# A feed-forward gate as one Silu on ScalarE, the six gates of a batch in three pairs between the scan's decays

## The chip, the cores and the metric

The kernel runs on one NeuronCore of a Trainium2 chip, as one program with five instruction streams: TensorE (PE), VectorE (DVE), ScalarE (ACT), GpSimd (POOL) and SyncE (SP, which only issues transfers here). The metric is the device time of one execution in microseconds. All rows come from one profiled execution.

## The reference, cut to what matters

Four sequences of 256 tokens and width 256 go through four blocks, each added to x:

```
x = x + tanh(g0) * attention(layernorm(x), ctx)
x = x + tanh(g1) * ffn(layernorm(x))
x = x + tanh(g2) * ssm(ctx, z = layernorm(x))
x = x + tanh(g3) * experts(layernorm(x))
```

The change is in the second, the gated feed-forward with 704 inner channels:

```
g = (x @ gate_w.T) * gate_s
u = (x @ up_w.T) * up_s
hdn = silu(g) * u            # silu(g) = g * sigmoid(g) = g/2 * (1 + tanh(g/2))
out = (hdn @ down_w.T) * down_s
```

The third block is a state-space scan over ctx: for 256 channels and 16 states, state = state * exp(delta * A) + delta * u * B, and y = sum over states of state * C. Its recurrence doesn't need x, so it can run beside the first two blocks.

## The kernel before, in words

After a front part (convolution, projections, softplus, and the attention of batch 0) comes a loop that is written out over the four batches b. In it the scan of the third block and the first two blocks of x run side by side. The kernel calls the x-part of a sequence "batch b"; the scan is cut into 64 units, 16 per batch.

A unit k of a batch works on 128 channels by 512 time steps of one state:

- ScalarE, `decay(b, k)` (line 487): exp(delta * A) into one of three PSUM banks. It waits until `times_c` three units back is done.
- VectorE, `scan(b, k)` (line 720): the recurrence in that bank, and at the end of the unit `times_c(b, k)` (line 732), the product with C into one of eight slots.
- TensorE, `add_y(b, k)` (line 1048): four transposing products that add the slot into y.
- GpSimd, `times_b` (line 348): delta*u*B for two units at a time, four pairs ahead. Between its pairs it computes the layernorms' powers (`power`, lines 320 and 323).

The feed-forward's 704 inner channels are six chunks i (the last one of 64). For each chunk:

- TensorE, `gate_up(b, i)` (line 1059): eight products of 128x256 into PSUM bank 6 + i % 2, gate in the left half and up in the right. From i = 2 on it waits until `hidden(b, i - 2)` has read the bank.
- ScalarE, `gate(b, i)` (line 497): one activation.
- VectorE, `hidden(b, i)` (lines 738 and 741): two operations, of which the second writes `hdn`.

When all six are there, TensorE does `down_x2(b)` (line 1068, 24 products), and VectorE adds its result to x in `x2(b)` (line 747) and takes the sums of the next layernorm.

Each engine runs its stream in the written order; the order is set by hand. TensorE's in a batch is: gate_up 0, project, gate_up 1, energy, add_y 0, gate_up 2, add_y 1, gate_up 3, add_y 2, turn_xl, add_y 3, gate_up 4, add_y 4, gate_up 5, add_y 5 and 6, turn_att, add_y 7, mix, add_y 8, down_x2, add_y 9, turn_z(b - 1), add_y 10 and 11, turn_x2, add_y 12 to 15. (`turn_...` transposes four 128x128 blocks; project, energy, turn_xl, turn_att, mix and turn_x2 belong to the attention and the layernorm of batch b + 1, and are absent in the last batch.) turn_z(b - 1) is absent in batch 0.

ScalarE's stream has, between the decays and the gates, the activations that answer these: `copy_qk`, `softmax_exp` (Exp), `copy_xlT` (line 400), `normalise`, `copy_attT` (line 415), `copy_zT(b - 1)` (line 479, between decays 12 and 13), `normed(xl)` and `copy_x2T`; in batch 2 also `save_y` (line 503) after decay 2. At a batch's start it has decay 0, `gate_x(b - 1)` (line 387), which needs a power that GpSimd computes behind its pair for unit 15, then decay 1. VectorE's stream has `row_max` after the scan of unit 3, a reciprocal at unit 6, `x1(b + 1)` (line 659 and sums) at unit 9 and `x2(b)` at unit 13.

ScalarE's functions come in sets; where an activation's function is not in the set that is loaded, an ACT_TABLE_LOAD stands ahead of it. Neither kernel writes these loads: they are put in when the kernel is built.

Of the kernel before, what the change touches and what calls it, by code (L numbers as in the profile page):

```python
# [6 lines left out]
P = 128  # L7
B, S, D = 4, 256, 256
# [6 lines left out]
NI = (INTER + P - 1) // P  # L15
# [23 lines left out]
def build(nc, io, out):  # L39
    f32, b16, u32, i32 = mybir.dt.float32, mybir.dt.bfloat16, mybir.dt.uint32, mybir.dt.int32  # L40
    ALU, ACT, AX = mybir.AluOpType, mybir.ActivationFunctionType, mybir.AxisListType
    ds = bass.ds
    ctx = ExitStack()
    with ctx:
        def sb(name, shape, dt=f32):
            return ctx.enter_context(nc.sbuf_tensor("sb_" + name, shape, dt))

        def sem(name):
            return ctx.enter_context(nc.semaphore(name))
# [5 lines left out]
        bq, bk = sb("bq", [P, 1]), sb("bk", [P, 1])  # L55
        gate_w, up_w = sb("gate_w", [P, DK_F, INTER]), sb("up_w", [P, DK_F, INTER])
        down_w = sb("down_w", [P, NI, D])
        gate_s, up_s, half_gs, both_s = (sb(n, [P, NI]) for n in ("gate_s", "up_s", "half_gs", "both_s"))
        down_s, dsg = sb("down_s", [P, D]), sb("dsg", [P, D])
        in_w = sb("in_w", [P, DI])  # L60
        conv_w, conv_b = sb("conv_w", [P, NC, DC]), sb("conv_b", [P, NC])
# [23 lines left out]
        neg_max, row_sum, row_inv = sb("neg_max", [P, TB]), sb("row_sum", [P, TB]), sb("row_inv", [P, TB])  # L85
        att = sb("att", [P, TB, S])
        attT = sb("attT", [P, TB, S])
        th = sb("th", [P, 2, S])
        ga = sb("ga", [P, 2, S])
        x2T = sb("x2T", [P, DK_F, S])  # L90
        hdn = sb("hdn", [P, NI, S])
# [53 lines left out]
        ps = ctx.enter_context(nc.psum_tensor("ps", [P, 8, 512], f32))  # L145
# [15 lines left out]
        act_step, pool_step = sem("act_step"), sem("pool_step")  # L161
        front_step, attn_step, feed_step, keys_step = (sem(n + "_step") for n in ("front", "attn", "feed", "keys"))
        ld_front2, ld_small2, ld_xp = sem("ld_front2"), sem("ld_small2"), sem("ld_xp")
        ga_scaled, d_ready, top_step = sem("ga_scaled"), sem("d_ready"), sem("top_step")
        dsg_ready, down_w_ready = sem("dsg_ready"), sem("down_w_ready")
        dve_passed, pool_passed = sem("dve_passed"), sem("pool_passed")
        veps_ready, rstd_ready, shift_ready = sem("veps_ready"), sem("rstd_ready"), sem("shift_ready")
# [201 lines left out]
        def _(act):  # L369
# [111 lines left out]
            def decay(b, k):  # L481
                g = b * UNITS + k
                half, state, c = g // (DS * NC), g // NC % DS, g % NC
                if g >= BANKS:

                    act.wait_ge(hc_ready, g - BANKS + 1)
                act.activation(h_ps[:, g % BANKS, :], delta[:, c, half * HT:half * HT + HT], ACT.Exp,  # L487
                               scale=A[:, c * DS + state:c * DS + state + 1]).then_inc(da_ready, 1)

            def gate(b, i):  # L490

                m, s = chunk(i), i % 2
                act.wait_ge(gu_ps, b * NI + i + 1)
                if i >= 2:

                    act.wait_ge(hdn_ready, b * NI + i - 1)
                act.activation(th[0:m, s, :], ps[0:m, 6 + s, 0:S], ACT.Tanh, scale=half_gs[0:m, i:i + 1])\
                    .then_inc(gate_act, 1)

            def save_y():  # L500
                act.wait_ge(y_added, HB * UNITS)
                for i in range(HB):
                    act.copy(y_half[:, i], yT_ps[:, i]).then_inc(y_saved, 1)

            for b in range(B):
                more = b < B - 1
                decay(b, 0)
                if b:
                    gate_x(b - 1, b * 2 + 2)
                decay(b, 1)  # L510
                if more:
                    normed(xl, (b + 1) * TB, 1, xl_ready)
                decay(b, 2)
                if b == HB:
                    save_y()
                gate(b, 0)
                decay(b, 3)
                if more:
                    copy_qk(b + 1)
                gate(b, 1)  # L520
                decay(b, 4)
                gate(b, 2)
                decay(b, 5)
                if more:
                    softmax_exp(b + 1)
                gate(b, 3)
                decay(b, 6)
                if more:
                    copy_xlT(b + 1)
                decay(b, 7)  # L530
                gate(b, 4)
                decay(b, 8)
                if more:
                    normalise(b + 1)
                gate(b, 5)
                decay(b, 9)
                if more:
                    copy_attT(b + 1)
                decay(b, 10)
                decay(b, 11)  # L540
                decay(b, 12)
                if b:
                    copy_zT(b - 1)
                decay(b, 13)
                if more:
                    normed(xl, (b + 1) * TB, b * 2 + 3, xl2_ready)
                decay(b, 14)
                if more:
                    copy_x2T(b + 1)
                decay(b, 15)  # L550
# [46 lines left out]
        def _(dve):  # L597
            front = Steps()
# [70 lines left out]
            dve.wait_ge(consts_ready, 1)  # L669
            for c in range(NC):  # L670
                dve.tensor_scalar(ident_d[:, c, :], ident[:, :], Dp[:, c:c + 1], None, ALU.mult).then_inc(d_ready, 1)
            dve.tensor_scalar(half_gs[:, :], gate_s[:, :], 0.5, None, ALU.mult).then_inc(front_step, front.one())
            dve.wait_ge(front_step, front.now())
            dve.tensor_tensor(both_s[:, :], half_gs[:, :], up_s[:, :], ALU.mult).then_inc(front_step, front.one())
            dve.wait_ge(gains_ready, 1)
            dve.tensor_scalar(dsg[:, :], down_s[:, :], gains[:, 2:3], None, ALU.mult).then_inc(dsg_ready, 1)

# [57 lines left out]
            def hidden(b, i):  # L735
                m, s = chunk(i), i % 2
                dve.wait_ge(gate_act, b * NI + i + 1)
                dve.scalar_tensor_tensor(ga[0:m, s, :], th[0:m, s, :], 1.0, ps[0:m, 6 + s, 0:S], ALU.add, ALU.mult)\
                   .then_inc(ga_scaled, 1)
                dve.wait_ge(ga_scaled, b * NI + i + 1)  # L740
                dve.scalar_tensor_tensor(hdn[0:m, i, :], ps[0:m, 6 + s, S:2 * S], both_s[0:m, i:i + 1], ga[0:m, s, :],  # L741
                                         ALU.mult, ALU.mult).then_inc(hdn_ready, 1)

            def x2(b):
# [7 lines left out]
            for b in range(B):  # L752
                more = b < B - 1
                if more:
                    attn.begin(b + 1)
                for k in range(UNITS):
                    scan(b, k)
                    if k == 1:
                        hidden(b, 0)
                    if k == 2:  # L760
                        hidden(b, 1)
                    if k == 3 and more:
                        row_max(b + 1)
                    if k == 4:
                        hidden(b, 2)
                    if k == 5:
                        hidden(b, 3)
                    if k == 6 and more:
                        normalise(b + 1)
                    if k == 7:  # L770
                        hidden(b, 4)
                    if k == 8:
                        hidden(b, 5)
                    if k == 9 and more:
                        x1(b + 1)
                        attn.end()
                    if k == 13:
                        x2(b)
                    times_c(b, k)

# [485 lines left out]
```

## Time and profile before

| what | value |
|---|---|
| median of 3 runs | 426.33 us (426.18 to 427.79) |
| the profiled execution | 425.77 us, span 424.0 us |
| the batch loop, first to last scan | 55.7 to 225.6 us |
| VectorE busy | 319.5 us, 75% of the span |
| TensorE busy | 339.2 us, 80% |
| ScalarE busy | 147.8 us, 35% |
| GpSimd busy | 102.9 us, 24% |
| VectorE busy in 53.4 to 214.0 us | 142.32 of 160.6 us |
| ScalarE busy in 53.4 to 214.0 us | 73.83 of 160.6 us |

The shares are averages over the whole span. Which engine sets the pace of the loop is seen in the engine's own timeline there: whether one instruction starts as soon as the one before has ended, and what ended the pauses.

### The profile page before, as it was taken

The page shows a single profiled execution, that of the slowest core. Times are in us where ns is not written, and L with a number is a line of the kernel's source. Part 1 is how long each engine was busy: PE and PEld are TensorE (multiplying, and loading weights), DVE is VectorE, ACT ScalarE, POOL GpSimd, SP SyncE. Part 2 cuts the span into 40 slices and gives each one's busy share as a digit, 9 for nine tenths or more (in the row PEclk, how much of TensorE's full clock was granted, in tenths as well). Part 3 has the DMA queues.
Part 4 walks back from the last instruction along what each step waited for, and adds up shares of the span by engine and source line. Part 5 has one row for each costly group of instructions (what it writes and reads, how often), then busy time and mean ns, then how long its engine had stood idle before and what let it go on. Part 6 is the DMA issues. An engine that isn't in the chain of part 4 may idle for free. (4 is left out here: it accounts for less than half of the span.)

```text
span 424.0 us, 6291 instructions
## 1 busy us (share of the span) xinstructions
PE 339.2 (80%) x2216; PEld 271.8 (64%) x2216; DVE 319.5 (75%) x804; ACT 147.8 (35%) x258; POOL 102.9 (24%) x75
## 2 busy tenths in 40 slices
PE   5654688949984899588663697989978999999797
PEld 1213575637763686466442586878867889988696
DVE  3935879996999599979958379739993987698720
ACT  2558566235624654434324244201421114212200
POOL 5050196354445544545200600000000000000000
PEclk9865589977998699969795599999996999999989
DMA  8596044232323222222100001010200021002100
GB/s 223 193 377 235 2 137 136 96 103 73 120 78 113 64 102 99 99 100 82 42 1 0 2 0 39 2 39 0 64 16 22 2 62 26 11 0 62 39 2 25
DMA packets 21098, 30.62 MB, mean 72 GB/s; under 512 B 3097, under 2 KB 11377, under 8 KB 20817
## 3 DMA queue, kind: packets, MB, share of 16 engines
q1 hardware_dynamic: 17376, 25.11, 19.1%
q10 hardware_dynamic: 3456, 5.04, 3.5%
q8 instruction: 14, 0.23, 0.2%
q0 software_dynamic: 240, 0.16, 0.2%
q14 instruction: 12, 0.09, 0.1%
HBM read 25.97 MB, written 1.18 MB: 64 GB/s over the span
## 5 line engine op out<-in xcount | busy, mean ns | idle before, releaser
L348 POOL TENSOR_TENSOR sb_arena<-sb_du,sb_arena 128x1024 f32<-128x1024 f32 x32 | 75.2, 2357 | 76.7 <-DVE ps L720 71.5
L720 DVE TENSOR_TENSOR_SCAN ps<-ps,sb_arena 128x512 f32<-128x512 f32 x64 | 78.2, 1222 | 13.7 <-ACT ps L487 11.3
L1048 PE MATMUL ps<-sb_ident,sb_arena 128*128 128x128 f32 x256 | 46.0, 312 | 23.0 <-DVE sb_arena L732 22.9
L1180 PE MATMUL ps<-sb_e_up,sb_arena 128*128 128x256 f32 x256 | 57.1, 382 | 0.8 <-DVE sb_arena L811 0.8
L1160 PE MATMUL ps<-sb_arena,sb_e_down 128*128 128x256 f32 x256 | 56.0, 379 | 0.1
L487 ACT ACTIVATE ps<-sb_delta,sb_A 128x512 f32<-128x512 f32 x64 | 43.7, 687 | 35.0 <-DVE sb_arena L732 32.4
L1048 PEld LDWEIGHTS ps<-sb_ident,sb_arena 128*128 128x128 f32 x256 | 32.7, 157 | 35.7 <-DVE sb_arena L732 32.7
L1180 PEld LDWEIGHTS ps<-sb_e_up,sb_arena 128*128 128x128 f32 x256 | 48.1, 190 | 7.9 <-DVE sb_arena L811 1.0
L1160 PEld LDWEIGHTS ps<-sb_arena,sb_e_down 128*128 128x128 f32 x256 | 48.6, 190 | 6.9 <-ACT sb_du L570 0.3
L732 DVE TENSOR_TENSOR sb_arena<-ps,sb_arena 128x512 f32<-128x512 f32 x64 | 43.9, 686 | 2.6
L811 DVE TENSOR_TENSOR sb_arena<-sb_arena,ps 128x2048 f32<-128x2048 f32 x8 | 18.3, 2286 | 30.5 <-PE ps L1172 30.5
L576 ACT ACTIVATE sb_arena<-ps 128x512 f32<-128x512 f32 x32 | 19.1, 597 | 55.8 <-PE ps L1160 55.7
L1172 PE MATMUL ps<-sb_arena 128*128 128x64 bf16 x768 | 27.6, 203 | 11.3 <-DMA sb_arena<-sb_arena 8.8
L1172 PEld LDWEIGHTS ps<-sb_arena 128*128 128x128 bf16 x768 | 27.0, 105 | 12.8 <-issue 7.5
L1059 PE MATMUL ps<-sb_x2T,sb_gate_w 128*128 128x256 f32 (+1 forms) x96 | 29.4, 435 | 3.2 <-DVE sb_hdn L741 2.0
L958 PE MATMUL ps<-sb_ident,sb_xl 128*128 128x128 f32 x48 | 9.2, 325 | 25.6 <-ACT sb_xl L387 25.0
L1059 PE MATMUL ps<-sb_x2T,sb_up_w 128*128 128x256 f32 (+1 forms) x96 | 28.1, 420 | 0.0
L1068 PE MATMUL ps<-sb_down_w,sb_hdn 128*128 128x256 f32 (+1 forms) x96 | 25.9, 418 | 0.0
L320 POOL TENSOR_TENSOR sb_rstd<-sb_veps,sb_minus_half 128x2 f32<-128x2 f32 (+2 forms) x11 | 10.5, 952 | 63.2 <-DVE sb_veps L623 63.2
L958 PEld LDWEIGHTS ps<-sb_ident,sb_xl 128*128 128x128 f32 x48 | 6.4, 163 | 28.3 <-issue 22.4
L570 ACT COPY sb_du<-ps 128x512 f32<-128x512 f32 x16 | 9.0, 587 | 43.8 <-PE ps L1134 43.8
L1059 PEld LDWEIGHTS ps<-sb_x2T,sb_gate_w 128*128 128x128 f32 (+1 forms) x96 | 18.4, 210 | 7.8 <-DVE sb_hdn L741 3.9
(141 smaller groups left out, 481.7 us busy)
## 6 DMA issues: line engine op xcount, KB each, us to landing
sb_arena<-bc_scratch SPq DMA_DIRECT2D x64, 256.0 KB, 3.4
sb_arena<-sb_arena SPq DMA_DIRECT2D x32, 96.0 KB, 2.2
sb_e_down<-e_downT ACTq DMA_DIRECT2D x1, 2048.0 KB, 9.3
sb_e_up<-e_up ACTq DMA_DIRECT2D x1, 2048.0 KB, 15.7
sb_x<-x SPq DMA_DIRECT2D x1, 1024.0 KB, 8.0
out<-sb_delta SPq DMA_DIRECT2D x8, 128.0 KB, 1.7
sb_gate_w<-gate_wT SPq DMA_DIRECT2D x1, 704.0 KB, 7.7
sb_up_w<-up_wT SPq DMA_DIRECT2D x1, 704.0 KB, 9.1
```

The costliest lines, as they stand in the source:

```text
L348: pool.tensor_tensor(dBu[:, slot], du[:, :, half * HT:half * HT + HT], bbc[:, slot, :].unsqueeze(1).to_broadcast([P, NC, HT]), ALU.mult).t ...
L487: act.activation(h_ps[:, g % BANKS, :], delta[:, c, half * HT:half * HT + HT], ACT.Exp, scale=A[:, c * DS + state:c * DS + state + 1]).the ...
L576: act.activation(GT[:, 2 * n:2 * n + 2, :], ps[:, 5 + n % 2, :].rearrange("p (r t) -> p r t", r=2), ACT.Silu).then_inc(g_ready, 1)
L720: dve.tensor_tensor_scan(h_ps[:, g % BANKS, :], h_ps[:, g % BANKS, :], dBu[:, g // NC % STATES, g % NC, :], 0.0, ALU.mult, ALU.add).then_i ...
L732: dve.tensor_tensor(hc[:, g % SLOTS, :], h_ps[:, g % BANKS, :], cbc[:, state % STATES, :], ALU.mult)\
L811: dve.tensor_tensor(mine, mine, W_ps.rearrange("p j g r -> p r g j"), ALU.mult)\
L1048: last = pe.matmul(yT_ps[:, t // TB, t % TB, c * P:c * P + P], hc[:, g % SLOTS, t * P:t * P + P], ident[:, :], is_transpose=True, start=Fa ...
L1059: last = pe.matmul(ps[0:m, 6 + s, n * S:n * S + S], w[:, k, i * P:i * P + m], x2T[:, k, :], start=(k == 0), stop=(k == DK_F - 1))
L1068: last = pe.matmul(down_ps_v[:, t, :], hdn[0:m, i, t * P:t * P + P], down_w[0:m, i, :], start=(i == 0), stop=(i == NI - 1))
L1160: last = pe.matmul(ps[:, 5 + n % 2, r * S:r * S + S], e_down[:, k, row * NK:row * NK + NK], xnT[:, k, :], start=(k == 0), stop=(k == DK_F ...
L1172: last = pe.matmul(W_ps[:, j], Y[:, s, j, :], XW[:, s, q, :, j], start=(q == 0), stop=(q == PARTS - 1))
L1180: last = pe.matmul(out_ps[s], GT[:, r, s * P:s * P + P], e_up[:, r, :], start=(r == 0), stop=(r == ROWS - 1))
```

## The change

The gate becomes one Silu with the scale gate_s, and the first of VectorE's two operations in `hidden` goes, with the tile `th` and the two small products in the front that made its scales. On ScalarE the gates stand in pairs: gates 0 and 1 after decay 3 and copy_qk, gates 2 and 3 after decay 6 and copy_xlT, gates 4 and 5 after decay 9. On VectorE, `hidden` 0 to 5 move from units 1, 2, 4, 5, 7, 8 to units 3, 4, 6, 7, 9, 10, `x1` from unit 9 to 11, and `x2` from unit 13 to 14. TensorE's, GpSimd's and SyncE's streams are as they were.

```diff
-                act.activation(th[0:m, s, :], ps[0:m, 6 + s, 0:S], ACT.Tanh, scale=half_gs[0:m, i:i + 1])\
+                act.activation(ga[0:m, s, :], ps[0:m, 6 + s, 0:S], ACT.Silu, scale=gate_s[0:m, i:i + 1])\
                     .then_inc(gate_act, 1)
...
                 decay(b, 2)
                 if b == HB:
                     save_y()
+                decay(b, 3)
+                if more:
+                    copy_qk(b + 1)
                 gate(b, 0)
-                decay(b, 3)
-                if more:
-                    copy_qk(b + 1)
                 gate(b, 1)
                 decay(b, 4)
+                decay(b, 5)
+                if more:
+                    softmax_exp(b + 1)
+                decay(b, 6)
+                if more:
+                    copy_xlT(b + 1)
                 gate(b, 2)
-                decay(b, 5)
-                if more:
-                    softmax_exp(b + 1)
                 gate(b, 3)
-                decay(b, 6)
-                if more:
-                    copy_xlT(b + 1)
                 decay(b, 7)
+                decay(b, 8)
+                if more:
+                    normalise(b + 1)
+                decay(b, 9)
                 gate(b, 4)
-                decay(b, 8)
-                if more:
-                    normalise(b + 1)
                 gate(b, 5)
-                decay(b, 9)
                 if more:
                     copy_attT(b + 1)
                 decay(b, 10)
...
-            dve.tensor_scalar(half_gs[:, :], gate_s[:, :], 0.5, None, ALU.mult).then_inc(front_step, front.one())
-            dve.wait_ge(front_step, front.now())
-            dve.tensor_tensor(both_s[:, :], half_gs[:, :], up_s[:, :], ALU.mult).then_inc(front_step, front.one())
...
                 dve.wait_ge(gate_act, b * NI + i + 1)
-                dve.scalar_tensor_tensor(ga[0:m, s, :], th[0:m, s, :], 1.0, ps[0:m, 6 + s, 0:S], ALU.add, ALU.mult)\
-                   .then_inc(ga_scaled, 1)
-                dve.wait_ge(ga_scaled, b * NI + i + 1)
-                dve.scalar_tensor_tensor(hdn[0:m, i, :], ps[0:m, 6 + s, S:2 * S], both_s[0:m, i:i + 1], ga[0:m, s, :],
+                dve.scalar_tensor_tensor(hdn[0:m, i, :], ps[0:m, 6 + s, S:2 * S], up_s[0:m, i:i + 1], ga[0:m, s, :],
                                          ALU.mult, ALU.mult).then_inc(hdn_ready, 1)
```

## Rows read from the trace of the kernel before

**Rows 1.** Timeline: start us, us, engine, line, out<-in, count, [idle before <-releaser]. VectorE, batch marks.

```profile
57.65 1.22 DVE L720 TENSOR_TENSOR_SCAN ps<-ps,sb_arena 128x512 f32<-128x512 f32 x1
...
100.10 1.23 DVE L720 TENSOR_TENSOR_SCAN ps<-ps,sb_arena 128x512 f32<-128x512 f32 x1 [2.54 <-ACT ps L487]
...
143.40 1.23 DVE L720 TENSOR_TENSOR_SCAN ps<-ps,sb_arena 128x512 f32<-128x512 f32 x1 [2.54 <-ACT ps L487]
...
187.68 1.23 DVE L720 TENSOR_TENSOR_SCAN ps<-ps,sb_arena 128x512 f32<-128x512 f32 x1 [2.55 <-ACT ps L487]
...
218.38 1.23 DVE L720 TENSOR_TENSOR_SCAN ps<-ps,sb_arena 128x512 f32<-128x512 f32 x1 [3.66 <-ACT ps L487]
```

**Rows 2.** Timeline of VectorE: units with and without a hidden, and x1.

```profile
93.63 1.22 DVE L720 TENSOR_TENSOR_SCAN ps<-ps,sb_arena 128x512 f32<-128x512 f32 x1
94.94 0.69 DVE L732 TENSOR_TENSOR sb_arena<-ps,sb_arena 128x512 f32<-128x512 f32 x1
...
103.55 1.22 DVE L720 TENSOR_TENSOR_SCAN ps<-ps,sb_arena 128x512 f32<-128x512 f32 x1
104.68 0.41 DVE L738 SCALAR_TENSOR_TENSOR sb_ga<-sb_th,ps 128x256 f32<-128x256 f32 x1
105.12 0.48 DVE L741 SCALAR_TENSOR_TENSOR sb_hdn<-ps,sb_both_s,sb_ga 128x256 f32<-128x256 f32 x1
105.52 0.68 DVE L732 TENSOR_TENSOR sb_arena<-ps,sb_arena 128x512 f32<-128x512 f32 x1
106.11 1.22 DVE L720 TENSOR_TENSOR_SCAN ps<-ps,sb_arena 128x512 f32<-128x512 f32 x1
...
107.83 0.68 DVE L732 TENSOR_TENSOR sb_arena<-ps,sb_arena 128x512 f32<-128x512 f32 x1
...
121.76 0.72 DVE L659 SCALAR_TENSOR_TENSOR sb_x<-ps,sb_gains,sb_x 128x512 f32<-128x512 f32 x1
...
124.34 0.68 DVE L732 TENSOR_TENSOR sb_arena<-ps,sb_arena 128x512 f32<-128x512 f32 x1
```

**Rows 3.** Timeline of ScalarE in the front part and after the loop: table loads.

```profile
28.05 1.28 ACT L451 ACT_TABLE_LOAD   x1
29.35 1.06 ACT L451 ACTIVATE sb_arena<-sb_arena 128x1024 f32<-128x1024 f32 x1
...
224.25 1.28 ACT L554 ACT_TABLE_LOAD   x1
```

**Rows 4.** Timeline of ScalarE in the loop.

```profile
128.24 0.59 ACT L479 COPY sb_u<-ps 128x512 f32<-128x512 f32 x1 [2.50 <-PE ps L958]
128.72 0.70 ACT L487 ACTIVATE ps<-sb_delta,sb_A 128x512 f32<-128x512 f32 x1
...
144.91 1.05 ACT L503 COPY sb_arena<-ps 128x512 f32<-128x512 f32 x2
...
146.84 0.47 ACT L404 ACTIVATE sb_qT<-ps,sb_bq 128x256 f32<-128x256 f32 x1
...
147.55 0.47 ACT L497 ACTIVATE sb_th<-ps,sb_half_gs 128x256 f32<-128x256 f32 x1
```

**Rows 5.** Timeline of TensorE in batch 1 (last row: in batch 3).

```profile
96.60 1.91 PE L1059 MATMUL ps<-sb_x2T,sb_gate_w 128*128 128x256 f32 x4
...
107.02 1.03 PE L1059 MATMUL ps<-sb_x2T,sb_gate_w 128*128 128x256 f32 x4
...
108.75 0.60 PE L1048 MATMUL ps<-sb_ident,sb_arena 128*128 128x128 f32 x4
109.18 0.60 PE L958 MATMUL ps<-sb_ident,sb_xl 128*128 128x128 f32 x4
...
121.25 5.93 PE L1068 MATMUL ps<-sb_down_w,sb_hdn 128*128 128x256 f32 x24
...
207.99 8.11 PE L1068 MATMUL ps<-sb_down_w,sb_hdn 128*128 128x256 f32 x24
```

**Rows 6.** Timeline of VectorE in the front part, behind the two removed products.

```profile
30.44 0.69 DVE L680 TENSOR_SCALAR sb_arena<-sb_arena 128x1024 f32<-128x1024 f32 x1 [5.93 <-ACT sb_arena L451]
```

More of the change, by code:

```diff
@@ L57, in build @@
         down_w = sb("down_w", [P, NI, D])
-        gate_s, up_s, half_gs, both_s = (sb(n, [P, NI]) for n in ("gate_s", "up_s", "half_gs", "both_s"))
+        gate_s, up_s = sb("gate_s", [P, NI]), sb("up_s", [P, NI])
         down_s, dsg = sb("down_s", [P, D]), sb("dsg", [P, D])
@@ L87, in build @@
         attT = sb("attT", [P, TB, S])
-        th = sb("th", [P, 2, S])
         ga = sb("ga", [P, 2, S])
@@ L163, in build @@
         ld_front2, ld_small2, ld_xp = sem("ld_front2"), sem("ld_small2"), sem("ld_xp")
-        ga_scaled, d_ready, top_step = sem("ga_scaled"), sem("d_ready"), sem("top_step")
+        d_ready, top_step = sem("d_ready"), sem("top_step")
         dsg_ready, down_w_ready = sem("dsg_ready"), sem("down_w_ready")
@@ L515, in _ @@
                     save_y()
-                gate(b, 0)
                 decay(b, 3)
@@ L519, in _ @@
                     copy_qk(b + 1)
+                gate(b, 0)
                 gate(b, 1)
                 decay(b, 4)
-                gate(b, 2)
                 decay(b, 5)
@@ L525, in _ @@
                     softmax_exp(b + 1)
-                gate(b, 3)
                 decay(b, 6)
@@ L529, in _ @@
                     copy_xlT(b + 1)
+                gate(b, 2)
+                gate(b, 3)
                 decay(b, 7)
-                gate(b, 4)
                 decay(b, 8)
@@ L534, in _ @@
                     normalise(b + 1)
+                decay(b, 9)
+                gate(b, 4)
                 gate(b, 5)
-                decay(b, 9)
                 if more:
@@ L757, in _ @@
                     scan(b, k)
-                    if k == 1:
+                    if k == 3:
                         hidden(b, 0)
-                    if k == 2:
+                    if k == 4:
                         hidden(b, 1)
@@ L763, in _ @@
                         row_max(b + 1)
-                    if k == 4:
+                    if k == 6:
                         hidden(b, 2)
-                    if k == 5:
+                    if k == 7:
                         hidden(b, 3)
@@ L769, in _ @@
                         normalise(b + 1)
-                    if k == 7:
+                    if k == 9:
                         hidden(b, 4)
-                    if k == 8:
+                    if k == 10:
                         hidden(b, 5)
-                    if k == 9 and more:
+                    if k == 11 and more:
                         x1(b + 1)
                         attn.end()
-                    if k == 13:
+                    if k == 14:
                         x2(b)
```

## The prediction, made before the changed kernel ran

> **What bounds the kernel now.** I read the busy shares first, then the waits of the batch loop, then VectorE's timeline there. In the loop VectorE sets the pace: a unit's scan, its times_c and the next scan stand without a gap, and the only pauses of note are at the batch marks, where the second scan of a batch waits 2.5 us for a decay [rows 1]. So the reader is to see two things: VectorE's period, and how late ScalarE may be before a scan waits.
>
> The period [rows 2]. Scan to times_c is 1.31 (94.94 - 93.63), times_c to the next scan 0.59 (106.11 - 105.52; I use 0.60): a plain unit is 1.91. A unit with a hidden is 2.57: scan, 1.13 to the first operation, 0.44 to the second, 0.40 to times_c, 0.60. row_max makes scan to times_c 1.72. x1 takes 2.58 from its start to times_c, and x2 I take as 2.61 from the same timeline's pattern (product, then the same sums). Scan 1 of batches 0 to 3 starts at 57.65, 100.10, 143.40 and 187.68: batches of 42.45, 43.30 and 44.28, and in batch 3 scan 13 is 30.70 behind scan 1 [rows 1].
>
> **The change part by part.** All times below count from scan 1 of a batch.
>
> *VectorE loses the first operation of hidden.* A hidden unit becomes 1.13 + 0.40 + 0.60 = 2.13, 0.44 less. hidden 0 now shares unit 3 with row_max (1.13 + 0.40 + 0.58 + 0.60 = 2.71) and hidden 2 shares unit 6 with the reciprocal (2.31). Unstalled, a batch is then: units 1 and 2 3.82, unit 3 2.71, unit 4 2.13, unit 5 1.91, unit 6 2.31, unit 7 2.13, unit 8 1.91, units 9 and 10 4.26, unit 11 with x1 4.31, units 12 and 13 3.82, unit 14 with x2 4.34: scan 15 starts at 33.65. The hand-over to the next batch doesn't change: in batch 0 scan 15 starts at 93.63 and scan 1 at 100.10 [rows 1, 2], 6.47 later, through GpSimd's pair and power and gate_x, which wait for scan 15. x2 at unit 14 is still ahead of them. Sum 40.12, against 42.45: a gain of 2.33. In batches 1 and 2, where the first gate came late for hidden 0 before, it is 3.18 and 4.16.
>
> *ScalarE gains table loads.* After Tanh and Silu the first Exp has a load (28.05), and after the loop's Exps the last Silu has one (224.25) [rows 3]: Exp and Silu aren't in one set. So a pair of gates costs two loads, 24 in all. One is 1.28, and the Exp behind it starts 0.02 after its end; neighbours that overlapped by 0.1 no longer do, so I put 1.30. 31 us in a loop where ScalarE idles 87 looks hidden; it depends on where they stand, and so I follow each pair to the decay behind it. Decay k may start after times_c(k - 3), so ScalarE has about two units of slack, 3.8 us less its 0.69.
>
> Pair 1 (behind decay 3 and copy_qk). Batch 1: decay 1 ends just ahead of scan 1, normed xl and decay 2 end at 1.56 (save_y, the next one in batch 2, starts at +1.51 [rows 1, 4]), decay 3 at 2.17, copy_qk (0.71 from its start to the gate's [rows 4], 0.82 to its end) at 2.93. Load 4.23, gate 0 4.71, gate 1 5.08, load 6.38, decay 4 7.08. Scan 4 would be at 3.82 + 2.71 = 6.53: a stall of 0.58. In batch 0 decay 3 ends at 0.8, so none. In batch 2 save_y takes 1.05, 0.95 of it net: a stall of 1.55.
>
> Pair 2 (behind decay 6 and copy_xlT). copy_xlT needs TensorE's turn_xl, and TensorE has gate_up 3 and add_y 2 ahead of it in order; gate_up 3 waits for hidden 1, now at unit 4 and not 2. From hidden 1's end (batch 0: scan 4 6.53 + 1.13 + 0.48 = 8.14): gate_up 3 1.83 (1.73 from 107.02 to 108.75, 0.1 for a start after a wait), add_y 2 0.43, turn_xl 0.60 [rows 5], copy_xlT 0.59 [rows 4], to 11.69; load, gates 2 and 3 (0.47 and 0.37), load, decay 7 0.69: 15.86. Scan 7 would be at 12.88: a stall of 3.0 (part of it at hidden 2, which waits for gate 2). ScalarE is idle from the end of decay 6, at 7.9, until turn_xl. Before, both gates and decay 6 stood ahead of copy_xlT, and nothing waited for it.
>
> Pair 3 (behind decay 9, copy_attT behind it). Scan 7 at 15.89, hidden 3 ends at 17.50, gate_up 5 until 19.43, add_y 5 and 6 0.88, turn_att 0.60, copy_attT 0.62, at 21.53; load, decay 10: 23.53. Scan 10 would be at 15.89 + 2.13 + 1.91 + 2.13 = 22.06: a stall of 1.5. The load ahead of gate 4 is hidden.
>
> down_x2 starts when hidden 5 is done, at 1.67 behind scan 10. In batches with turn_z decay 13 waits behind copy_zT, which waits for down_x2: from its start to the end of decay 13 it was 128.72 + 0.70 - 121.25 = 8.17 [rows 4, 5]. So decay 13 ends at scan 10 + 9.84, and scan 13 would be at scan 10 + 2.13 + 4.31 + 1.91 = 8.35: a stall of 1.5 in batches 1 and 2. x1 at unit 11 is no later than mix (done near 23.8), and decays 14 and 15 stay in time by 0.3 and 3 us.
>
> Batch 3 has no attention: gates 0 and 1 follow decay 3 at once, decay 4 is there at 5.4 against 5.95, decay 7 at 11.9 against 12.1, decay 10 at 18.1 against 18.3: no stall by 0.2 to 0.5. Scan 10 is at 18.29, scan 13 at 28.16 and not 30.70. Before, the down_x2 ran 8.11 us there, 2.18 above the other [rows 5]; if it does so again, scan 13 is at 30.3. x2 is a unit later, and the last gate_x, load and Silu hang on it: -1.3 to +0.9 in all; I take -1.0, as TensorE is busier just before.
>
> *The front.* Two products of 128x6 go; behind them VectorE idles 5.93 us [rows 6]. Nothing.
>
> *Silu for Tanh.* The front's Silu and Tanh come from ScalarE at the same length per element; bound: 0.47 a gate [rows 4] as before, or 0.1 more, which in pair 2 is 0.2 a batch.
>
> **The sum.** Batch 0: 40.12 + 3.0 + 1.5 - 42.45 = +2.2. Batch 1: 40.12 + 0.6 + 3.0 + 1.5 + 1.5 - 43.30 = +3.4. Batch 2: the same with 1.55, less 44.28: +3.4. Batch 3: -1.0. Together +8.0 us: the profiled execution 425.8 becomes 433.8, and the median, 0.56 above it, 434.3. The expert part behind the loop is shifted and not changed.
>
> *A rule against this.* The rows say 24 loads of 1.30. The Trainium skill ("ScalarE: Activation LUTs", section on table sets as the hidden batching unit) says to group activations by set and to do all of one before switching; this kernel can't group further, because a batch's gates need its own layernorm. The same page, on what ACT_TABLE_LOAD costs, adds a drain of 1.38 us to each switch, 2.66 in all, which over 24 would be 64 us of ScalarE where the rows give 31. The row disagrees: the Exp starts 0.02 behind the load [rows 3].
>
> **Rivals.**
> (a) *Faster: the switches cost nothing on the path.* Place: the two loads of pair 2 and the one behind copy_attT. If Silu and Exp could share a set, stalls 2 and 3 are 0.4 and 0.2, and the gains are 1.7, 1.1, 2.1 and 1.0: -5.9, 420.4. It decides below about 0.65 us a load, since three loads lie on the path in each of three batches. For it: ScalarE's idle 87 us, and that Tanh needed no load behind Silu. Against: the loads of rows 3. 0.08, other ways of being faster (a decay chain shorter than I read) included.
> (b) *TensorE at its lower clock.* It now waits for hidden 1, 2 and 3 two units later in each batch. A gate half takes 1.91 at the lower clock and 1.03 at the higher (1.2 and 2.4 GHz) [rows 5]. Chain 2 would grow by 1.7 for gate_up 3 and 0.6 for the rest, chain 3 by 1.7 and 1.0, down_x2 by 2.2: about 7 a batch. At half of that in three batches +10.8: 445. For it: gaps of 1 to 2.9 us between gate_ups. Against: by the durations above TensorE is still busy for some seven tenths of this stretch. 0.14.
> (c) *A switch costs twice the load*, because the engine empties first (the drain of that page). From rows: another 1.3 a load puts 2.6 on stall 2, 1.3 on stall 3 and 1.8 to 2.6 on stall 1, and batch 3 loses about 5: +24, 458. Against: rows 3. 0.04.
> (d) *A wash.* If copy_xlT's chain is 2 us shorter than I read (add_y and the turn overtaken by nothing, gate_up 3 fed earlier), stalls 2 and gains cancel: 426 to 429. 0.07.
> The forecast itself, 430.5 to 438.5, has 0.67.
>
> **Numbers.** A change of 0.5%, 2.1 us, is about what a measurement of this kernel tells from none. Faster: 0.08. Same: 0.05. Slower: 0.87. The range 429.5 to 443 leaves out (a), (c), most of (d) and the upper part of (b).
>
> **What would show each step.** ScalarE: 24 loads of 1.28 at the gates and decays, busy time up by about 31. VectorE: 24 operations fewer in the loop, a wait for gate 2 of about 1.8 and at scan 7 of about 1.2 in batches 0 to 2, a wait at scan 10 of 1.5, at scan 4 of 0.6 and 1.6 in batches 1 and 2, at scan 13 of 1.5 there. Scan 1 of the batches at 57.6, 102.3, 149.0, 196.7. TensorE: gate_up 3 directly behind hidden 1. I am wrong if ScalarE waits for VectorE ahead of decay 7, if scan 7 doesn't wait, or if TensorE's gate halves take 1.9 in mid-batch.

## The result, and the profile after

The changed kernel takes 437.12 us (median of 4 runs, 436.9 to 439.11), the kernel before 427.06 in the same comparison: a ratio of 1.0234, 95% interval 1.0203 to 1.0265. It is slower by 10.1 us; the prediction had 434.3, 8.0 slower. A second set of runs (below) gave 1.0203 (1.0144 to 1.0261). The profiled execution took 437.19 us, its span is 435.4. In the experiments below, the run with copy_xlT moved had one slow execution, the profiled one (431.65 us, where the five others took 422.31 to 427.69, median 424.89): its ratio leaves that one out, and of its profile only batches 0 to 2 are read.

First the busy times, and of the costliest groups the scan and the decay, with the same two groups of before behind them (line, engine, operation, out<-in, count | busy, mean ns | idle before and its releaser):

```profile
span 435.4 us, 6289 instructions
PE 340.5 (78%) x2216; PEld 272.9 (63%) x2216; DVE 309.5 (71%) x778; ACT 177.6 (41%) x282; POOL 102.9 (24%) x75
...
L716 DVE TENSOR_TENSOR_SCAN ps<-ps,sb_arena 128x512 f32<-128x512 f32 x64 | 78.3, 1223 | 27.8 <-ACT ps L486 25.3
...
L486 ACT ACTIVATE ps<-sb_delta,sb_A 128x512 f32<-128x512 f32 x64 | 41.9, 681 | 5.1 <-DVE sb_arena L728 2.5
```

```profile
L720 DVE TENSOR_TENSOR_SCAN ps<-ps,sb_arena 128x512 f32<-128x512 f32 x64 | 78.2, 1222 | 13.7 <-ACT ps L487 11.3
L487 ACT ACTIVATE ps<-sb_delta,sb_A 128x512 f32<-128x512 f32 x64 | 43.7, 687 | 35.0 <-DVE sb_arena L732 32.4
```

The table loads that are new, on ScalarE:

```profile
L496 ACT ACT_TABLE_LOAD x12 | 15.4, 1283 | 0.2
L486 ACT ACT_TABLE_LOAD x12 | 15.4, 1283 | 0.2
```

VectorE does 10.0 us less (319.5 before), ScalarE 29.8 us more (147.8 before), of which 30.8 are 24 loads. Both changes of work are as the diff says. What made the kernel slower is in the other column: the scans waited 25.3 us for decays, where they waited 11.3 before. ScalarE, which waited 32.4 us for VectorE ahead of its decays before, now does so for 2.5.

VectorE's timeline, all rows at a batch mark or behind a pause, as [rows 1] of before:

```profile
61.13 1.22 DVE L716 TENSOR_TENSOR_SCAN ps<-ps,sb_arena 128x512 f32<-128x512 f32 x1
...
105.99 1.23 DVE L716 TENSOR_TENSOR_SCAN ps<-ps,sb_arena 128x512 f32<-128x512 f32 x1 [2.53 <-ACT ps L486]
...
113.11 1.23 DVE L716 TENSOR_TENSOR_SCAN ps<-ps,sb_arena 128x512 f32<-128x512 f32 x1 [0.48 <-ACT ps L486]
...
120.07 0.48 DVE L734 SCALAR_TENSOR_TENSOR sb_hdn<-ps,sb_up_s,sb_ga 128x256 f32<-128x256 f32 x1 [1.71 <-ACT sb_ga L496]
...
122.43 1.23 DVE L716 TENSOR_TENSOR_SCAN ps<-ps,sb_arena 128x512 f32<-128x512 f32 x1 [1.22 <-ACT ps L486]
...
130.63 1.23 DVE L716 TENSOR_TENSOR_SCAN ps<-ps,sb_arena 128x512 f32<-128x512 f32 x1 [1.98 <-ACT ps L486]
...
140.58 1.23 DVE L716 TENSOR_TENSOR_SCAN ps<-ps,sb_arena 128x512 f32<-128x512 f32 x1 [1.52 <-ACT ps L486]
...
152.99 1.23 DVE L716 TENSOR_TENSOR_SCAN ps<-ps,sb_arena 128x512 f32<-128x512 f32 x1 [2.54 <-ACT ps L486]
...
200.88 1.23 DVE L716 TENSOR_TENSOR_SCAN ps<-ps,sb_arena 128x512 f32<-128x512 f32 x1 [2.54 <-ACT ps L486]
...
229.29 1.23 DVE L716 TENSOR_TENSOR_SCAN ps<-ps,sb_arena 128x512 f32<-128x512 f32 x1 [3.92 <-ACT ps L486]
```

The reader is to see that batch 1 (from 105.99) has five pauses that batch 1 of before had not: at scan 4 (113.11), at hidden 2 (120.07), at scans 7, 10 and 13 (122.43, 130.63, 140.58). The pause at each batch mark is the one that was there.

ScalarE's timeline where the largest of them is made, and TensorE's beside it:

```profile
114.52 0.68 ACT L486 ACTIVATE ps<-sb_delta,sb_A 128x512 f32<-128x512 f32 x1
117.66 0.58 ACT L399 COPY sb_xlT<-ps 128x512 f32<-128x512 f32 x1 [2.46 <-PE ps L951]
118.27 1.28 ACT L496 ACT_TABLE_LOAD   x1
119.56 0.84 ACT L496 ACTIVATE sb_ga<-ps,sb_gate_s 128x256 f32<-128x256 f32 x2
120.42 1.28 ACT L486 ACT_TABLE_LOAD   x1
121.71 1.30 ACT L486 ACTIVATE ps<-sb_delta,sb_A 128x512 f32<-128x512 f32 x2
```

```profile
114.76 1.13 PE L1052 MATMUL ps<-sb_x2T,sb_gate_w 128*128 128x256 f32 x4 [0.84 <-DVE sb_hdn L734]
115.73 1.03 PE L1052 MATMUL ps<-sb_x2T,sb_up_w 128*128 128x256 f32 x4
116.59 0.60 PE L1041 MATMUL ps<-sb_ident,sb_arena 128*128 128x128 f32 x4
117.03 0.60 PE L951 MATMUL ps<-sb_ident,sb_xl 128*128 128x128 f32 x4
...
120.61 2.08 PE L1052 MATMUL ps<-sb_x2T,sb_gate_w 128*128 128x256 f32 x4 [2.54 <-DVE sb_hdn L734]
122.47 1.72 PE L1052 MATMUL ps<-sb_x2T,sb_up_w 128*128 128x256 f32 x4
```

gate_up 3 starts when hidden 1 is done (114.25 + 0.46), add_y 2 and turn_xl follow, and only then copy_xlT, a load, two gates, a load and decay 7. ScalarE sat idle for 2.46 us in front of the copy with gate 2's input (gate_up 2, done near 113.5) long there, and then had 4.05 us of work between the copy's start and decay 7's.

Where the 11.4 us between the two profiled spans lie, by the starts of the same scans:

| stretch | before | after | difference | predicted |
|---|---|---|---|---|
| start to scan 1 of batch 0 | 57.65 | 61.13 | +3.48 | 0 |
| batch 0 | 42.45 | 44.86 | +2.41 | +2.2 |
| batch 1 | 43.30 | 47.00 | +3.70 | +3.4 |
| batch 2 | 44.28 | 47.89 | +3.61 | +3.4 |
| batch 3 from scan 1 to scan 13 | 30.70 | 28.41 | -2.29 | -2.5 |
| from there to the first expert layernorm (234.68, 246.95) | 16.30 | 17.66 | +1.36 | +1.5 |
| the rest | 189.3 | 188.5 | -0.9 | 0 |

### The profile page after: what moved, and what is told of

Read it like the earlier page. It is cut to its first block, busy times and chain, and to the rows that moved or that the text cites. A ratio compares the mean times of both kernels' runs of the same rounds, so it can differ in the third digit from the quotient of the medians.

```text
span 435.4 us, 6289 instructions
## 1 busy us (share of the span) xinstructions
PE 340.5 (78%) x2216; PEld 272.9 (63%) x2216; DVE 309.5 (71%) x778; ACT 177.6 (41%) x282; POOL 102.9 (24%) x75
## 3 DMA queue, kind: packets, MB, share of 16 engines
HBM read 25.97 MB, written 1.18 MB: 62 GB/s over the span
## 4 chain that ended last, share of the span: by engine, by line
PE 29%; DVE 13%; issue 4%; ACT 2%; DMA 2%; SPq 1%; POOL 0%; DVEq 0%; ACTq 0%; POOLq 0%
PE ps L1173 10%; PE ps L1153 6%; PE ps L1165 6%; PE ps L1127 2%; PE ps L1140 2%; DVE sb_arena L902 2%; DMA sb_arena<-sb_arena 2%; PE ps L1061 1%; SPq L281 1%; DVE sb_arena L804 1%; DVE sb_top L816 1%; PE ps L1052 1%; DVE ps L716 1%; DVE sb_topi L821 1%; DVE sb_arena L910 1%
## 5 line engine op out<-in xcount | busy, mean ns | idle before, releaser
L716 DVE TENSOR_TENSOR_SCAN ps<-ps,sb_arena 128x512 f32<-128x512 f32 x64 | 78.3, 1223 | 27.8 <-ACT ps L486 25.3
L1173 PE MATMUL ps<-sb_e_up,sb_arena 128*128 128x256 f32 x256 | 57.1, 382 | 0.8 <-DVE sb_arena L804 0.8
L1041 PE MATMUL ps<-sb_ident,sb_arena 128*128 128x128 f32 x256 | 40.1, 292 | 20.2 <-DVE sb_arena L728 20.2
L1041 PEld LDWEIGHTS ps<-sb_ident,sb_arena 128*128 128x128 f32 x256 | 31.1, 148 | 28.2 <-DVE sb_arena L728 22.9
L1052 PE MATMUL ps<-sb_x2T,sb_gate_w 128*128 128x256 f32 (+1 forms) x96 | 32.6, 472 | 16.6 <-DVE sb_hdn L734 15.8
L486 ACT ACTIVATE ps<-sb_delta,sb_A 128x512 f32<-128x512 f32 x64 | 41.9, 681 | 5.1 <-DVE sb_arena L728 2.5
L1165 PEld LDWEIGHTS ps<-sb_arena 128*128 128x128 bf16 x768 | 27.1, 105 | 12.4 <-issue 7.5
L1052 PEld LDWEIGHTS ps<-sb_x2T,sb_gate_w 128*128 128x128 f32 (+1 forms) x96 | 19.8, 225 | 23.3 <-DVE sb_hdn L734 18.7
L1052 PE MATMUL ps<-sb_x2T,sb_up_w 128*128 128x256 f32 (+1 forms) x96 | 30.4, 448 | 0.0
L1061 PE MATMUL ps<-sb_down_w,sb_hdn 128*128 128x256 f32 (+1 forms) x96 | 24.1, 396 | 5.9 <-DVE sb_hdn L734 5.9
L1052 PEld LDWEIGHTS ps<-sb_x2T,sb_up_w 128*128 128x128 f32 (+1 forms) x96 | 21.5, 224 | 5.1
L1061 PEld LDWEIGHTS ps<-sb_down_w,sb_hdn 128*128 128x128 f32 (+1 forms) x96 | 16.9, 189 | 12.5 <-DVE sb_hdn L734 6.8
```

Source lines behind the costliest of these rows:

```text
L716: dve.tensor_tensor_scan(h_ps[:, g % BANKS, :], h_ps[:, g % BANKS, :], dBu[:, g // NC % STATES, g % NC, :], 0.0, ALU.mult, ALU.add).then_i ...
L1041: last = pe.matmul(yT_ps[:, t // TB, t % TB, c * P:c * P + P], hc[:, g % SLOTS, t * P:t * P + P], ident[:, :], is_transpose=True, start=Fa ...
L1052: last = pe.matmul(ps[0:m, 6 + s, n * S:n * S + S], w[:, k, i * P:i * P + m], x2T[:, k, :], start=(k == 0), stop=(k == DK_F - 1))
L1061: last = pe.matmul(down_ps_v[:, t, :], hdn[0:m, i, t * P:t * P + P], down_w[0:m, i, :], start=(i == 0), stop=(i == NI - 1))
L1165: last = pe.matmul(W_ps[:, j], Y[:, s, j, :], XW[:, s, q, :, j], start=(q == 0), stop=(q == PARTS - 1))
L1173: last = pe.matmul(out_ps[s], GT[:, r, s * P:s * P + P], e_up[:, r, :], start=(r == 0), stop=(r == ROWS - 1))
```

## The experiments

Each run is compared with runs of the kernel before on the same chip. Since the start of the first scan wanders (see the front, below), the column "loop" is the time from scan 1 of batch 0 to scan 13 of batch 3 in the run's profile, which is free of it: 160.7 before, 168.2 after.

| run | median us | ratio to before, 95% | first scan at | batches 0, 1, 2 | batch 3, scan 1 to 13 | loop |
|---|---|---|---|---|---|---|
| changed kernel again | 435.60 | 1.0203 (1.0144 to 1.0261) | 55.1 | 44.91, 46.53, 47.83 | 28.42 | 167.7 |
| Tanh for Silu | 423.07 | 0.9877 (0.9831 to 0.9923) | 59.7 | 41.47, 42.01, 43.02 | 28.37 | 154.9 |
| order alone | 432.73 | 1.0108 (1.0063 to 1.0152) | 56.3 | 42.82, 44.43, 44.49 | 32.64 | 164.4 |
| product alone | 417.61 | 0.9768 (0.9716 to 0.9821) | 58.9 | 39.64, 40.53, 42.85 | 25.31 | 148.3 |
| copy_xlT moved | 426.20 | 0.9936 (0.9880 to 0.9993) | 57.1 | 42.38, 43.61, 45.47 | 31.70 | 163.2 |
| copy_zT moved | 431.59 | 1.0063 (1.0036 to 1.0091) | 59.1 | 44.87, 45.28, 46.41 | 24.42 | 161.0 |
| three moves | 417.79 | 0.9779 (0.9723 to 0.9835) | 56.0 | 41.23, 40.80, 42.79 | 25.97 | 150.8 |
| three moves again | 417.68 | 0.9765 (0.9727 to 0.9803) | 57.9 | 40.16, 40.81, 41.77 | 24.41 | 147.2 |
| before, copy_zT moved | 424.22 | 0.9895 (0.9842 to 0.9948) | 57.4 | 42.45, 43.30, 45.33 | 26.94 | 158.0 |
| three moves, Tanh | 411.95 | 0.9601 (0.9565 to 0.9637) | 58.3 | 39.65, 39.60, 39.63 | 24.14 | 143.0 |
| three moves, hidden 1 earlier | 417.84 | 0.9763 (0.9727 to 0.9799) | 54.5 | 41.31, 40.81, 41.77 | 24.62 | 148.5 |

**Are the loads on the path?** The changed kernel with Tanh for Silu:

```diff
-                act.activation(ga[0:m, s, :], ps[0:m, 6 + s, 0:S], ACT.Silu, scale=gate_s[0:m, i:i + 1])\
+                act.activation(ga[0:m, s, :], ps[0:m, 6 + s, 0:S], ACT.Tanh, scale=gate_s[0:m, i:i + 1])\
```

> The changed kernel with Tanh in place of Silu and nothing else: no table loads in the loop, same order, same VectorE work (the gate is then wrong in value). Theory (two loads lie on the path behind copy_xlT and one behind copy_attT): the waits of VectorE at hidden 2 and scan 7 shrink from 2.9 to about 0.5 a batch, at scan 10 from 2.0 to about 0.1; scan 13 still waits 1.5 in batches 1 and 2; about 422. Rival (the order alone does it, the loads are hidden by ScalarE's idle time): within 2 us of the changed kernel, 435 to 439. Rival (a load costs more than its row): below 415.

423.07 against 435.60, and 12.8 to 13.3 us less in the loop. The first theory had 422. The loads aren't hidden: 24 of them cost 13 of their 31 us. The wait at scan 7 is gone, and at hidden 2 0.30 to 1.35 are left with no load in the way, from copy_xlT's place and a late TensorE ahead of it (in batch 0 the halves of gate_up 2 took 2.07 and 1.73, at the lower clock); at scan 10 it is 0.28, at scan 13 1.52 as before.

**What does the order alone cost?** The changed kernel's order with the arithmetic of before (Tanh with half_gs into th, both operations of VectorE, and the scales both_s and half_gs from the front; the lines of the gate and of VectorE's first operation are shown):

```diff
-                act.activation(ga[0:m, s, :], ps[0:m, 6 + s, 0:S], ACT.Silu, scale=gate_s[0:m, i:i + 1])\
+                act.activation(th[0:m, s, :], ps[0:m, 6 + s, 0:S], ACT.Tanh, scale=half_gs[0:m, i:i + 1])\
...
+                dve.scalar_tensor_tensor(ga[0:m, s, :], th[0:m, s, :], 1.0, ps[0:m, 6 + s, 0:S], ALU.add, ALU.mult)\
+                   .then_inc(ga_scaled, 1)
```

> The changed kernel's order of all engines with the arithmetic of before: Tanh, and both operations of VectorE, no table loads. Theory: the order alone costs little, since VectorE's period hides the moved gates: +0.5, +1.1, +0.1 and 0 us in the four batches, about 428.5, with a wait at scan 13 of about 1.5 in batches 1 and 2. Rival (the order costs the 10 us): 435 to 438.

432.73, between the two expectations. Batches 0 to 2 are as the theory had them (+0.4, +1.1, +0.2). Batch 3, where the theory had 0, was 1.9 us longer, and the timeline of TensorE there says why:

```profile
195.94 2.08 PE L1059 MATMUL ps<-sb_x2T,sb_gate_w 128*128 128x256 f32 x4 [4.17 <-DVE sb_hdn L741]
197.81 1.72 PE L1059 MATMUL ps<-sb_x2T,sb_up_w 128*128 128x256 f32 x4
...
212.63 7.72 PE L1068 MATMUL ps<-sb_down_w,sb_hdn 128*128 128x256 f32 x24 [3.21 <-DVE sb_hdn L741]
```

With hidden 5 at unit 10, down_x2 starts 22.65 us behind the batch's scan 1, where it started at 20.31 before (207.99 - 187.68). That is 2.3 later, and it takes 0.4 less than the 8.11 of [rows 5]; copy_zT and decay 13 wait for it (5.61 us at scan 13, 3.66 before). TensorE idles 3.2 us ahead of it, and it took 7.72 where it took 6.03 in the other batches, so it was long here, as it was in before's profile. The order alone thus costs 3.7 us in the loop.

**What is VectorE's operation worth?** The kernel before without the first operation:

```diff
-                dve.scalar_tensor_tensor(ga[0:m, s, :], th[0:m, s, :], 1.0, ps[0:m, 6 + s, 0:S], ALU.add, ALU.mult)\
-                   .then_inc(ga_scaled, 1)
-                dve.wait_ge(ga_scaled, b * NI + i + 1)
-                dve.scalar_tensor_tensor(hdn[0:m, i, :], ps[0:m, 6 + s, S:2 * S], both_s[0:m, i:i + 1], ga[0:m, s, :],
+                dve.scalar_tensor_tensor(hdn[0:m, i, :], ps[0:m, 6 + s, S:2 * S], both_s[0:m, i:i + 1], th[0:m, s, :],
                                          ALU.mult, ALU.mult).then_inc(hdn_ready, 1)
```

> The kernel before with the first of VectorE's two operations of hidden left out (the gate is then tanh alone): no other change. Theory (VectorE sets the pace of the loop): 24 times 0.44 us less, 416 to 417, batches of 39.8, 40.7 and 41.6. Rival (something else sets the pace as soon as VectorE has less to do): 421 to 427.

417.61, 10.9 less than before, which confirms that VectorE sets the pace. Batches 0 and 1 lost 2.8 each, six times 0.46. Batch 2 lost only 1.4 (x1 waited 0.62 us there for TensorE's mix, and hidden 2 0.34 for its gate) and batch 3 5.4: its down_x2 took 5.93 and not the 8.11 of [rows 5]. So three parts make up the change: about -12.4 in the loop for the product, +3.7 for the order, +13 for the loads, against +7.4 measured. These add to +4.3: each was taken against another kernel, and down_x2 in batch 3 took 8.11, 7.72, 5.93 and 6.03 us in the profiles used. Taken one after the other along the three kernels (order alone, then Tanh for Silu, then the changed kernel) they add up by themselves: +3.7 for the order, -9.5 for the product within it (164.4 to 154.9, of which 1.7 is down_x2), +13.3 for the loads.

**The front.** The changed kernel once more:

> The changed kernel once more, for the front part: in its first profile the first scan started 3.5 us later than in the profile of before, and only two products of 128x6 differ there. Theory (when the input transfers land varies from run to run): the first scan starts anywhere between 55.5 and 59.5, in this kernel as in the three others, and the time of the loop from scan 1 of batch 0 to scan 13 of batch 3 is 168.2 again. Rival (the change delays the front): 59.2 here, 55.7 in the kernel with before's front. Time 436 to 438.

The first scan starts at 55.10 in this profile, and at 54.5 to 59.7 over the thirteen profiles of this case, with either version of the front (59.2 in the changed kernel's first profile, 58.9 in the run with the product left out, which has before's two small products). The loop took 167.7. The rows that differ between the first profiles are TensorE's first project and a later projection; before, after and after again:

```profile
12.00 0.70 PE L971 MATMUL ps<-sb_ctxT,sb_wqT 128*128 128x256 f32 x2 [2.29 <-DMA sb_bk<-bk]
...
25.77 1.98 PE L1017 MATMUL ps<-sb_xdbl,sb_dt_w 8*128 8x512 f32 x4 [0.67 <-ACT sb_xdbl L433]
```

```profile
13.79 0.70 PE L964 MATMUL ps<-sb_ctxT,sb_wqT 128*128 128x256 f32 x2 [4.00 <-DMA sb_bk<-bk]
...
28.00 3.77 PE L1010 MATMUL ps<-sb_xdbl,sb_dt_w 8*128 8x512 f32 x4 [0.67 <-ACT sb_xdbl L432]
```

```profile
11.92 0.70 PE L964 MATMUL ps<-sb_ctxT,sb_wqT 128*128 128x256 f32 x2 [1.10 <-DMA sb_bk<-bk]
...
24.86 1.98 PE L1010 MATMUL ps<-sb_xdbl,sb_dt_w 8*128 8x512 f32 x4 [0.67 <-ACT sb_xdbl L432]
```

The first project, released by a bias of half a kilobyte (bk), started 1.8 us later in the changed kernel's first profile, and a projection took twice as long. The granted clock was 0.50 in that projection of the first profile of after and 1.00 in before's. The 3.5 us in front of the loop are spread between runs: the changed kernel itself came without them the second time.

**Chain 2 alone.** The changed kernel with copy_xlT behind decay 7:

```diff
                 decay(b, 6)
-                if more:
-                    copy_xlT(b + 1)
                 gate(b, 2)
                 gate(b, 3)
                 decay(b, 7)
+                if more:
+                    copy_xlT(b + 1)
```

> The changed kernel with one move on ScalarE: copy_xlT(b + 1) from ahead of gates 2 and 3 to behind decay 7. Theory (gates 2 and 3 and their two loads stood in line behind a copy that waits for gate_up 3, add_y 2 and turn_xl on TensorE): ScalarE then does the load and gate 2 while TensorE still works on gate_up 3; decay 7 is there 12.7 us after scan 1, scan 7 wants it at 12.9, so the waits at hidden 2 and scan 7 (2.9 a batch) go in batches 0 to 2: 8.8 us less, about 428 where the changed kernel has 437. Rival (the two loads by themselves are too long for ScalarE's slack of 3 us): the wait moves to scan 7 and stays above 2; 434 to 437.

426.20, by the ratios 2.6 to 2.9% or 11 to 12 us below the changed kernel's two sets; batches 0 to 2 of the profile are 8.3 us shorter than in its first, against 8.8 by the theory. The wait at hidden 2 is gone in all batches and that at scan 7 too, but for 1.05 and 1.01 in batches 0 and 2, where gate_up 3 was late for gate 3 (in batch 0 it stood behind a gate_up 2 whose up half took 1.91 us, at the lower clock). The rival's wait of over 2 us didn't come: what was too long was the line of copy, loads and gates, not the loads.

**The wait for down_x2.** The changed kernel with copy_zT behind decay 14:

```diff
-                if b:
-                    copy_zT(b - 1)
                 decay(b, 13)
                 if more:
                     normed(xl, (b + 1) * TB, b * 2 + 3, xl2_ready)
                 decay(b, 14)
+                if b:
+                    copy_zT(b - 1)
```

> The changed kernel with one move on ScalarE: copy_zT(b - 1) from ahead of decay 13 to behind decay 14. Theory (decay 13 waits behind it for down_x2): the waits at scan 13 go, 1.5 in batches 1 and 2 and 3.9 in batch 3: 6.9 us less, about 430. Rival (x2 at unit 14 waits for down_x2 just as long): 434 to 437, with a wait of VectorE for line 1061.

431.59. Scan 13 waits in no batch: -1.7, -1.5 and -4.0. Of the last, 1.91 came back as the rival had it, though not all of it: x2 waited for a down_x2 that took 9.31 us after 2.29 idle us.

```profile
217.74 9.31 PE L1061 MATMUL ps<-sb_down_w,sb_hdn 128*128 128x256 f32 x24 [2.29 <-DVE sb_hdn L734]
```

**All three moves** (copy_xlT and copy_zT as above, copy_attT from behind gate 5 to behind decay 10):

> The changed kernel with three moves on ScalarE: copy_xlT behind decay 7, copy_attT behind decay 10, copy_zT behind decay 14. All 24 table loads stay. Theory: no wait of VectorE above 1.5 inside a batch is left (0.5 and 1.3 at scan 4 of batches 1 and 2 stay, from pair 1), batches of 40.2, 40.8 and 41.6, scan 13 of the last 24.5 behind its scan 1: 21 us less than the changed kernel, about 416, faster than the kernel before by 2.5%. Rival (24 loads, 31 us, can't be hidden in this loop): not below 425.

417.79 and, in a second set, 417.68:

> The changed kernel with the three moves once more, beside the kernel before on the same chip: ratio 0.975 to 0.982, 416 to 419. In the profile the batches are 40.8 to 42.8 again, wherever the first scan starts. Rival (its gain was the front part's luck): ratio above 0.985.

This is faster than both kernels: 2.2 to 2.4% below before, 18 to 19 us below the changed kernel, with all 24 loads in it. The loop fell by 17.4 us in the first profile and by 21.0 in the second. Batch 1 of its first profile on ScalarE, over the same stretch as the rows of the changed kernel:

```profile
107.74 0.68 ACT L486 ACTIVATE ps<-sb_delta,sb_A 128x512 f32<-128x512 f32 x1
108.44 1.28 ACT L496 ACT_TABLE_LOAD   x1
109.74 0.84 ACT L496 ACTIVATE sb_ga<-ps,sb_gate_s 128x256 f32<-128x256 f32 x2
110.59 1.28 ACT L486 ACT_TABLE_LOAD   x1
111.89 0.69 ACT L486 ACTIVATE ps<-sb_delta,sb_A 128x512 f32<-128x512 f32 x1
112.52 0.58 ACT L399 COPY sb_xlT<-ps 128x512 f32<-128x512 f32 x1
```

No instruction waits: decay 6, load, gates, load, decay 7 stand end to end, and scan 7 starts at 112.61, 0.03 behind decay 7. The copy that had waited 2.46 us finds its input ready. The other batches of this profile aren't free of waits: scan 7 waits 0.98, 1.02 and 1.72 us in batches 0, 2 and 3, in 0 and 3 with a gate_up half of 2.08 and of 1.86 at the lower clock ahead of it, and in 2 with a gate_up 2 that started 1.7 us later than in the second profile. In the second profile scan 7 waits in no batch. Scan 10 still waits 0.43 in batches 0 to 2 of both, where it waited about 2; the copy_attT move wasn't tried alone.

**How much of it isn't the Silu's?** The kernel before with copy_zT behind decay 14:

> The kernel before with copy_zT(b - 1) moved behind decay 14 and nothing else, to see how much of the run with three moves is not of the Silu. Theory: only the wait of 3.66 at scan 13 of the last batch goes: 3.4 us less than the kernel before, about 423 to 425. Rival (this copy delays the other batches too): 5 us or more.

424.22, a gain of 1.05% (0.5 to 1.6) that has nothing to do with the gate. The wait at scan 13 is gone, 3.8 us of batch 3, and 1.05 came back in batch 2, where hidden 2 waited 0.97 us for its gate. The three moves with the Silu are 6.5 us below it. Before's arithmetic in the paired order with all three moves wasn't run.

**What the loads still cost.** The three moves with Tanh for Silu:

> The run with three moves, with Tanh in place of Silu: no loads in the loop (the gate is then wrong in value). It measures what the 24 loads still cost when no copy stands in line with them. Theory: only the waits at scan 4, scan 7 and scan 10 that stand in the run with Silu go, 0.5 + 0.4 to 1.4 + 1.5 and 1.7 in the last batch, together about 6 us of the 31 us that the loads take: 411 to 413 where the Silu run has 417.8. Rival (the loads are fully hidden there): within 1 us of it.

411.95 against 417.68 on the same chip: 5.7 us for 24 loads (7.0 by the ratios, 4.1 and 7.8 by the loops of the two profiles), where they cost 13 in the changed kernel's order. In the profile VectorE waits nowhere in a batch but at its mark, and batches 0 to 2 take 39.6 each. This is also the measured value of the unstalled batch.

**One more try**, hidden 1 moved to unit 3, which frees gate_up 3 earlier:

> The run with three moves, and hidden 1 beside hidden 0 in VectorE's unit 3. Theory (the wait left at scan 7 is gate 3's for gate_up 3, which waits for hidden 1): gate_up 3 starts 0.7 us earlier in batches 0 and 1 and more in the last batch, where TensorE was idle for 3.2 us ahead of gate_up 2 and ran gate_up 3 at its lower clock; in batch 2 hidden 1 waits for gate 1. 1 to 3 us less than the run with three moves. Rival (TensorE's clock decides, and falls as before): no change.

417.84: no change. The wait at scan 7 was 0.83, 0.19, 0.18 and 0 us in the four batches (0.98, 0, 1.02 and 1.72 in the first profile of the three moves, none in the second), and in batch 3 down_x2 was late for x2 again (1.91). The intervals are too wide to tell 1 us.

## Why the prediction was right

- *VectorE's period.* A hidden unit was 2.57 and is 2.12 (122.43 to 124.55), 2.13 by the working. An unstalled batch was put at 40.12 and is 39.6 in the run without loads. Of the 0.5, 0.3 is x2: I took 2.61 from before, and at unit 14 it takes 2.29 (96.64 to 98.93), with no GpSimd product beside it (last section). The rest is the unit with the reciprocal, 2.16 and not 2.31, and some hundredths in each hidden unit.
- *The loads.* 24 of 1.283, each followed at once by its activation. The switches did cost, 13 us in the changed kernel's order and about 6 with the three moves. The Trainium skill ("ScalarE: Activation LUTs", Table sets: the hidden batching unit) has the rule to batch activation calls by set; these runs agree that a switch has a price, and show that it depends on where the switch stands. The starts at 118.27, 119.56, 120.42 and 121.71 follow each other with 0.01 to 0.02 us between one instruction's end and the next one's start, so nothing is spent on a switch but the load, and rival (c) falls. The Trainium skill ("ScalarE: Activation LUTs", What ACT_TABLE_LOAD costs) adds a drain of 1.38 us to each switch; this trace doesn't agree.
- *Pair 2.* Predicted 3.0, of which 1.8 at hidden 2 and 1.2 at scan 7. Measured 1.70 or 1.71, and 1.22, in each of three batches. Moving the one copy that the prediction named removed the wait at hidden 2 in all batches and most of that at scan 7.
- *Pair 1.* Predicted 0, 0.58 and 1.55; measured 0, 0.48 and 0.64 + 0.69.
- *Pair 3, the step that was too small.* Predicted 1.5, measured 2.01, 1.98 and 1.89 in the first profile and 2.05, 1.50 and 1.83 in the second. The term at fault is gate_up 4, which the working passed over: it comes after 2.54 idle us, its gate half takes 2.08 and not 1.13 (granted clock 0.54 from 120.6 to 124.2), and so gate_up 5 starts half a microsecond behind hidden 3's end and not at it. In batch 1 of the second profile the same gate_up came after the same pause at the higher clock (1.00), and there the wait was the predicted 1.50:

```profile
116.58 1.13 PE L1052 MATMUL ps<-sb_x2T,sb_gate_w 128*128 128x256 f32 x4 [2.54 <-DVE sb_hdn L734]
117.54 1.03 PE L1052 MATMUL ps<-sb_x2T,sb_up_w 128*128 128x256 f32 x4
```

This is rival (b), the lower clock, at one place, for half a microsecond a batch. It is also one of the prediction's own signs of being wrong, a gate half of 1.9 in mid-batch: it came, and its price was small.
- *down_x2 and decay 13.* Predicted 1.5 in batches 1 and 2, measured 1.52 and 1.53; batch 3 28.16, measured 28.41. That its down_x2 took 6 us and not 8 was luck: over the thirteen profiles it took 5.93 to 6.03 in six and 7.58 to 9.32 in seven, 7.72 in the run with the order alone and 9.31 with copy_zT moved.
- *The front and the rest.* Nothing was predicted; +3.5 and -0.9 were found in the first profile, and the front's is spread between runs. The loop with its tail is +8.8, where 8.0 was predicted. The medians, 10.1 and 7.1 us apart in the two sets, lie on either side of it.
- *Rival (a).* It fell: 24 loads stand in the trace, so Silu and Exp don't share a set here. Its arithmetic for a kernel without loads (420.4) came near the run with Tanh (423.07).

What the prediction didn't see is that the cause it named was a matter of three lines in one engine's order. It took the loads for a cost of the change, and with those lines moved they cost about 6 us.

## What to carry to other kernels

An engine that is idle for over half of a loop can't be given 31 us of work by its share; follow each piece to the next instruction that another engine waits for, in the order of the stream. Where a switch of tables has to stand in a stream of short, awaited activations, keep everything that waits for another engine (copies out of PSUM above all) behind the activation that the pacing engine needs, not between the switches. Measure the removed work and the added work each by itself: here a gain of 9.5 to 12 us and a loss of 17 looked like a small loss, and the gain could be had.

## What the runs showed of the hardware

*GpSimd beside VectorE.* The same operation on two elements takes 0.51 (at 90.63 before) while a GpSimd product runs beside it (88.75 to 91.11), and 0.17 in the changed kernel, where x2 is at unit 14 and GpSimd is idle. The rows of before, VectorE and GpSimd, and of after, VectorE:

```profile
90.63 0.51 DVE L622 TENSOR_SCALAR sb_minus_mean<-sb_mv 128x2 f32<-128x2 f32 x1
...
88.75 2.36 POOL L348 TENSOR_TENSOR sb_arena<-sb_du,sb_arena 128x1024 f32<-128x1024 f32 x1 [0.56 <-DVE ps L720]
```

```profile
98.75 0.17 DVE L621 TENSOR_SCALAR sb_minus_mean<-sb_mv 128x2 f32<-128x2 f32 x1
```

This holds in all thirteen profiles: this operation took 0.44 to 0.51 us in the 47 cases with a GpSimd product running, and 0.17 in the 70 without. What they contend for wasn't tried. It was worth 0.3 us to the change in each of batches 0 to 2.

*TensorE's clock after a pause.* Half a gate_up takes 1.03 us at the higher of the clock's two levels and 1.91 to 2.08 at the lower. A pause of the same length was followed by either: behind 2.54 us gate_up 4's gate half took 2.08 or 1.13, and in the last batch, behind 2.29 us, down_x2's 24 rows took 6.03 us in three profiles and 7.63 to 9.32 in four. Where a chain of waits passes through TensorE, such a pause can cost twice: the wait itself, and the work behind it. Which executions pay the second part, these runs don't tell.
